# More identity products in TensorE's opening gaps, and the first residual rows ahead of the third pair's statistics on VectorE

**Trace summary.** The page is one execution under the profiler, slowest core; times in us unless marked ns, Lnnn a source line. Parts: engine busy times, 40 slices in busy tenths (PEclk is TensorE's granted clock), DMA queues, the critical chain, the costliest instruction groups (busy, mean ns, idle before and its releaser), DMA issues.

```text
span 378.2 us, 6984 instructions
## 1 busy us (share of the span) xinstructions
PE 361.5 (96%) x2301; PEld 328.7 (87%) x2301; DVE 283.2 (75%) x782; ACT 257.3 (68%) x578; POOL 167.6 (44%) x190
## 2 busy tenths in 40 slices
PE   5748999999999999999999999999999999999997
PEld 5636989899898989899898989899898989888986
DVE  5698899587795869587795869587795869366675
ACT  3678985869597776869497776869497776562342
POOL 3775778435361555435361555435361555131000
PEclk9878999999999999999999999999999999999999
DMA  8512002011030303011030303011030000000001
GB/s 285 201 64 86 0 3 84 2 60 53 0 114 0 113 0 114 1 45 67 0 111 0 111 0 111 0 56 55 2 112 2 28 3 29 2 29 2 28 2 55
DMA packets 9964, 19.16 MB, mean 51 GB/s; under 512 B 1105, under 2 KB 1617, under 8 KB 9809
## 3 DMA queue, kind: packets, MB, share of 16 engines
q1 hardware_dynamic: 9648, 18.36, 14.4%
q10 hardware_dynamic: 288, 0.47, 0.4%
HBM read 14.62 MB, written 4.19 MB: 50 GB/s over the span
## 4 chain that ended last, share of the span: by engine, by line
PE 88%; DVE 4%; ACT 3%; DMA 2%; issue 1%; POOL 1%; SPq 0%; POOLq 0%; ACTq 0%; DVEq 0%
PE psum L430 16%; PE psum L402 14%; PE psum L331 10%; PE psum L332 10%; PE psum L330 10%; PE psum L465 7%; PE psum L343 7%; PE psum L377 3%; PE psum L353 3%; PE psum L359 2%; PE psum L455 2%; PE psum L365 2%; DMA ADJ<-in_adj 1%; DMA X<-in_x 1%; PE psum L445 1%
## 5 line engine op out<-in xcount | busy, mean ns | idle before, releaser
L1297 POOL TENSOR_TENSOR c_lo<-c,c_hi 128x512 fp32r<-128x512 f32 x16 | 26.2, 1639 | 82.5 <-DVE k_node L966 82.0
L1253 POOL TENSOR_TENSOR roots<-powers,minus_half 128x8 f32<-128x8 f32 x16 | 26.8, 1678 | 41.8 <-ACT adjT L659 41.3
L343 PE MATMUL psum<-adjT,h 128*128 128x256 f32 x128 | 33.5, 408 | 3.6 <-ACT h L665 3.6
L1305 POOL TENSOR_TENSOR sums_lo<-sums,sums_hi 128x650 fp32r<-128x650 f32 x16 | 24.7, 1542 | 25.0 <-ACT sums_hi L690 25.0
L1025 DVE TENSOR_TENSOR nmp_lo<-psum,nmp_hi 128x512 fp32r<-128x512 f32 x16 | 11.0, 690 | 32.3 <-ACT nmp_hi L740 32.3
L716 ACT ACTIVATE kL<-psum 32x256 fp32r<-32x256 f32 x32 | 12.0, 375 | 28.8 <-PE psum L445 28.4
L343 PEld LDWEIGHTS psum<-adjT,h 128*128 128x128 f32 x128 | 25.2, 207 | 7.2 <-ACT adjT L659 3.8
L465 PE MATMUL psum<-kern,msg 128*128 128x256 f32 x128 | 30.3, 379 | 0.5 <-DVE kern L1016 0.5
L430 PE MATMUL psum<-sums_hi,w_lo 128*128 128x256 f32 x168 | 29.8, 288 | 0.0
L330 PE MATMUL psum<-hT_hi,w_hi 128*128 128x512 f32 (+1 forms) x65 | 29.4, 452 | 0.0
L1016 DVE TENSOR_TENSOR kern<-kern,adjT 128x512 f32<-128x512 f32 x32 | 23.5, 774 | 7.3 <-POOL shift L1270 4.1
(11 more groups left out here) (161 smaller groups left out, 1076.3 us busy)
## 6 DMA issues: line engine op xcount, KB each, us to landing
ADJ<-in_adj SPq DMA_DIRECT2D x32, 256.0 KB, 3.3
X<-in_x SPq DMA_DIRECT2D x15, 256.0 KB, 3.7
out_y<-stretch_a SPq DMA_DIRECT2D x15, 256.0 KB, 2.1
stretch_a<-in_taps SPq DMA_DIRECT2D x1, 1088.0 KB, 8.1
gates_f<-in_gates SPq DMA_DIRECT2D x1, 576.0 KB, 5.1
X<-in_x ACTq DMA_DIRECT2D x1, 256.0 KB, 2.6
out_y<-stretch_a SPq DMA_DIRECT2D x2, 128.0 KB, 1.8
small<-in_small ACTq DMA_DIRECT2D x1, 200.5 KB, 3.9
```

What stands on the lines that cost most here:

```text
L343: last = pe.matmul(out[:, b * N:(b + 1) * N], h0[:, b * NT + mt, :], adjT[d][:, b, mt, :], start=mt == 0, stop=mt == NT - 1)
L1253: pool.tensor_tensor(roots0[q][:], powers0[:], minus_half[:], ALU.pow).then_inc(roots0_ready, 1)
L1297: pool.tensor_tensor(c1_lo[:, :, 2 * q:2 * q + 2, 2:2 + QPH], c1[q][:, :, C1PAD:C1PAD + N].rearrange("p b (j f) -> p f b j", f=4), c1_hi[: ...
L1305: pool.tensor_tensor(sums_lo[:, :, 2 * q:2 * q + 2, 1:SROW], sums[:, :, :, 0:SROW - 1], sums_hi[:, :, 2 * q:2 * q + 2, 1:SROW].bitcast(F32 ...
```

**Starting point.**

| what | value |
|---|---|
| profiled execution, its time | 380.06 us |
| its span | 378.2 us |
| TensorE (PE) busy | 361.5 us, 96% |
| VectorE (DVE) busy | 283.2 us, 75% |
| ScalarE (ACT) busy | 257.3 us, 68% |
| GpSimd (POOL) busy | 167.6 us, 44% |
| chain that ended last, share of PE | 88% |
| granted TensorE clock, 8 to 10 us | 1.00 |
| granted TensorE clock, 12 to 14 us | 0.54 |
| granted TensorE clock, 18 to 24 us | 1.00 |
| granted TensorE clock, 26 to 30 us | 0.50 |
| granted TensorE clock, from 32 us on | 1.00 |
| PE busy in 0 to 40 us | 27.8 us |
| PE busy in 40 to 48 us | 7.99 us |

**Reference program.**

```python
h = relu(layernorm(x))
d = adj.sum(axis=1) ** -0.5
x = x + (d[:, :, None] * adj * d[:, None, :]) @ (h @ W0) + bias0      # residual rows

h = relu(layernorm(x))
c = relu(bn1(conv1x1(h)))
x_conv = relu(bn2(conv17(c)) + h)                   # 17 taps along the nodes
s = h @ w_se.T + b_se
A = exp(-(|s_n|^2 + |s_m|^2 - 2 s_n.s_m))
x_nmp = A @ relu(h @ w_msg.T + b_msg)
x = x + gru([x_conv, x_nmp], h)                     # gates r, z, n
```

**Patch.** On TensorE the first `keep_busy` has 28 products and no longer 12, and four further calls are added: 3 products between `aggregate(0, 0)` and `project(0, ...)`, 10 and 4 products around `transpose_h(0)`, and 3 between `transpose_h(1)` and `project(2)`. On VectorE `measure_x(2, 0)`, which waits for the third pair's `x`, goes behind the residual rows and the row statistics of the first pair.

```diff
             pe.wait_ge(ident_ready, 1)
-            keep_busy(12)
+            keep_busy(28)
             aggregate(0, 0)
+            keep_busy(3)
             pe.wait_ge(small_loaded, 16)
             project(0, ps_out, uT_early)
             keep_busy(3)
...
             project(1, ps_out1, uT_early)
+            keep_busy(10)
             transpose_h(0)
+            keep_busy(4)
             pe.wait_ge(front_loaded, 16)
             message_inputs(0, 0)
...
             transpose_h(1)
+            keep_busy(3, ps_nmp)
             project(2)
...
-            measure_x(2, 0)
             residual0(0, 0, 0)
             measure_rows(0, 0)
             combine_rows(0)
+            measure_x(2, 0)
             combine_x(2)
```

**Estimate beforehand.** The prediction took TensorE, dense from about 40 us, to set the end, and a chain through all engines to bound the opening. It took 1.5 us as reaching the dense part: 378.8 us, 8 times in 10 between 377.8 and 379.9.

**After the run.** New time over old: 0.9959, so close to no change.

The kernel after takes 378.81 us (median of 9 runs, 378.47 to 379.06) against 380.26 us before (9 runs, 378.57 to 382.48). The ratio is 0.9959 with a 95% interval of 0.994 to 0.9978, that is 0.8 to 2.3 us less. Two things changed: the median, and the spread, which is 0.6 us after and 3.9 us before (2.4 us without the one run of 382.48 us, for which nothing here gives a reason).

The account below looks back on a forecast made before the run.

Parts of the forecast that it names:

- The new products in the front cost nothing: TensorE, ahead of the first aggregate: 32 added passes at about 0.11 us each end near 10.6 us, where it starts anyway.
- The prediction's rival: TensorE's front: new passes at 0.229 us end at 14.3 us, push the first aggregate up to 2.2 us; 381.5 us; slower 0.07.
- The residual rows ahead of the load: VectorE: first pair's residual rows and statistics, about 2.8 us, fit almost entirely before 17.11 us; norm some 2 us earlier.
- The second pair 1.1 us earlier: GpSimd: the second pair's norm, which hangs on this engine, comes about 1.1 us earlier.
- The ten products hand time back: TensorE before the first transpose: ten products (2.2 us) hand back part; transpose and message inputs still about 1.2 us earlier.
- The third projection 1.7 us earlier, 1.5 us at the end: End of the opening: third projection and residual rows waiting for it come some 1.7 us earlier; 1.5 us reaches the dense part.
- The wait of 0.66 us ahead of `c_hi`: Behind the second pair's norm: the 0.66 us wait for the slow first convolution goes too.

**Why the prediction held, and where its steps did not.**

The forecast was 378.8 us and the median is 378.81 us. The direction and the two places of the gain were foreseen; that the number came out to the hundredth is luck. Several terms of the chain were too large, above all the 1.1 us by which the second pair was to come earlier (0.23 us) and the 1.5 us that were to reach the end (1.0 us), and an effect that it did not have made up for them.

**The cause.** The opening became shorter in two places. First, VectorE's residual rows no longer stand behind the statistics of the third pair's `x`, whose load landed between 16.8 and 17.7 us in the profiles with the old order: counted from GpSimd's first reciprocal root, the second pair's residual rows start 0.46 us earlier (21.34 - 7.25 = 14.09 and 21.57 - 7.02 = 14.55 us). Second, ScalarE's write of `c_hi`, the high part of the first convolution's result, no longer waits 0.66 us for that convolution, which makes the stretch from those rows to the third projection 0.78 us shorter. Together 1.24 us, less 0.23 us by which the first root happened to start later, is the 1.01 us by which the third projection and all behind it moved. What lies behind kept its length: from the first long convolution to the end it is 337.4 us in both profiles. VectorE's order alone brought both (13.92 us to those rows, and from them 11.11 us to the projection in place of 11.90): with it and no product added the kernel took 378.69 us, ratio 0.9948 (0.9932 to 0.9965), at a granted clock of 0.50 in two stretches. In the change as made, the 36 products add nothing to the median that can be measured on top of the order.

**The two parts replace each other.** All products with the old order took 378.92 us, ratio 0.9946 (0.9929 to 0.9962). The wait ahead of `c_hi` goes either because TensorE's slow stages start 2 us earlier or because they run at full clock; it can go only once. With all products the clock also holds in the front. What that can be worth shows where only those around the first transpose were added: three runs with a mean clock of 0.995 had a median of 378.96 us, four with 0.986 or 0.987 one of 380.6 us. Neither group of products alone was clear of noise: those around the first transpose gave 0.9984 (0.9966 to 1.0001), those of the front 0.9986 (0.9968 to 1.0005).

**The new products in the front cost nothing.** Right. The 32 further passes ended at 10.4 us, (8.92 - 5.49) / 32 = 0.11 us each, and the first aggregate started 0.23 us later than before, no more than the first root did. The prediction's rival, that the new products run as slow as the opening's, at 0.229 us a pass, and end only at 14.3 us, did not come. How its delay of 2.2 us makes 381.5 us, 1.2 us above the time before, the prediction does not work out.

**The residual rows ahead of the load.** Right: the prediction had the first pair's norm ready some 2 us earlier; on GpSimd it was ready at 19.6 us and not at 22.2, 2.5 us earlier.

**The second pair 1.1 us earlier.** This step failed: its norm came 0.23 us earlier. The prediction let the front's gain run through to the second pair. But ScalarE's copy of the third pair's adjacency matrix waits for its own load until 14.95 us, and the second pair's `h` and its aggregates stand behind it; the projection came at 20.15 us and before at 19.89. An engine that finishes earlier only reaches the next wait, and that wait was a load. It is the fault that the change mends on VectorE, left in place on ScalarE: GpSimd had the last input of `h` ready at 15.09 us, and `h` started at 15.76. What an order with `h` first would gain was not tried.

**The ten products hand time back.** The prediction had them hold the first transpose; they do, by 1.5 us (its input is ready at 21.8 us, it starts at 23.38). The transpose came 0.50 us and the message inputs 0.88 us earlier, where the prediction had about 1.2 us. But that cost nothing. Without these ten and the four behind the transpose it started at 21.41 us, TensorE then waited 2.57 us and not 1.32 us for the second pair's norm, and the kernel took 378.60 us.

**The third projection 1.7 us earlier, 1.5 us at the end.** Both were too large: 1.01 us and 1.0 us between the two profiles. The wait of 0.66 us ahead of `c_hi` was right, the 1.1 us under it was the failed step.

**What filled the sum.** The medians differ by 1.45 us, the two profiled executions by 1.08 us (380.06 and 378.98). The kernel before has executions that lose more than its profile shows. In a series of 13 runs of the kernel before, the five with a mean clock of 0.986 had a median of 379.9 us, the eight with 0.982 or less one of 381.0 us; in a second series of 13 it was 380.1 us for seven and 381.0 us for six. In the profile with only the products around the first transpose the half clock of the front lasted until 18 us, where it ended by 14 in the profile before, and the second pair's rows came 15.86 us behind the first root and not 14.55. And at an equal clock of 0.991 the kernel with only the front's products spread from 378.89 to 380.79 us; in its profile the load of `x` took 4.83 us where it had taken 4.20. The whole change does not wait for this load and holds the clock, and spreads by 0.6 us. That the clock and the load also widen the times of the kernel before is inferred from kernels with the same old order, for the load from single executions; how much of the 0.37 us between the two differences belongs to which was not measured.

The Trainium skill, "DMA: Bandwidth & Descriptors", section "Latency and other measured facts", gives an access latency of the main memory of 0.2 us on average and 2 us under high load. No run here measures that latency by itself; what the traces show is that the same transfer took 4.20 us in one execution and 4.83 us in another. The Trainium skill, "TensorE: Matmul & The Clock Gate", section "Architectural detail: the array is 16× 32×32, not 1× 128×128", calls the queues of ScalarE and VectorE strictly first in, first out. The trace agrees: before the change VectorE stood idle for 3.69 us ahead of a statistic that nothing needed yet, although the first projection, which the residual rows behind it wait for, had ended about 1 us before that idle time did.

**What to carry to other kernels.**

Where an engine takes its instructions in order, put what waits for a load behind what is ready: it gains the part of the wait in which other work was ready, as far as the next wait lets it through. That it also takes the load's jitter out of the time is likely here and was not measured apart. Before filling gaps to hold a clock, ask which engine waits for the slow stage; ahead of the first convolution's result it was 0.66 us, and starting the stage 2 us earlier removed it as well as the full clock did. Two cures for one wait do not add up, so each part of a change is worth timing alone.

**What the runs showed of the hardware.**

- In the opening the granted clock reads 1.00, yet the first 24 passes of the identity took 5.49, 5.26 and 4.38 us in three kernels that do the same there, 0.23 to 0.18 us a pass, where later ones take 0.11 us; 56 passes took 7.91 to 9.24 us. In the four executions with 56 passes the pace goes up inside them, and the trace's first record of the clock, a rise, lies there too, at 4.5, 5.2, 6.6 and 7.3 us; ahead of the first record the column reads 1.00. The Trainium skill, "TensorE: Matmul & The Clock Gate", section "Seeing it yourself", warns that the clock events in a trace are not always reliable. Here the records that there are agree with the pace of the passes; what misleads is the column ahead of the first of them, where a pass took 0.229 us beside a 1.00.
- With the same instructions in the front, the half clock lasted from about 10 to 14 us in one execution and from about 8 to 18 us in another, although TensorE was busy for 3.75 us without a gap in it.
- GpSimd's root of four values per partition took 1.04 us for the first pair's rows and 2.00 us for the second's. In the second case VectorE ran subtractions of 1.35 us and more beside it, in the first only operations of at most 0.3 us each; that the one causes the other was not tested.
